# Two transformer layers on one core: the first expert unit's products between the last attention scores, two norms on ScalarE

## The edit

Six things move. The 12 gate and up matmuls of the first unit of each layer are cut into four parts of three, `gate_up_part`, and issued in four slots of step c = 7, into banks that the finished maxima have left; the second unit then waits for the last exponentials in place of the first unit, and the gate and up banks are paired differently. The logits are turned and taken some slots earlier, in another bank. Two normalisations, the first batch element's ahead of layer 1's attention and the second's ahead of the FFN, go from VectorE (subtract, multiply) to ScalarE (scale and bias, with the bias -mean * rstd as a new small VectorE operation). Layer 1's projection weights are split in six pieces after units 7 to 12 in place of two pieces after units 13 and 14. Layer 1's output bias is added one step later on GpSimd.

```diff
-BANK_G, BANK_U, BANK_Y = (0, 1), (2, 3), (4, 5)
+BANK_G, BANK_U, BANK_Y = (0, 2), (1, 3), (4, 5)
-BANK_LOGITS = (0, 7)
+BANK_LOGITS = (T2, 7)
+FIRST_UNIT_AT = ((4, 7, 10, 12), (4, 8, 10, 13))
...
         def weight_piece(n):
...
+            if n == 2 or n >= 7:
+                cols = slice(0, DM) if n == 2 else slice(P * (n - 7), P * (n - 6))
+                return [w[:, :, cols] for w in WO], stage_wo[:, :, cols]
+            cols = slice(GW, 3 * DM) if n == 1 else slice(GW * max(n - 3, 0), GW * (max(n - 3, 0) + 1))
+            return [w[:, :, cols] for w in WQKV], stage_qkv[:, :, cols]
...
# TensorE, attention_step
-                    if c == 7 and u == 6 and layer == 0:
+                    if c == 7 and u == 5 and layer == 0:
                         turn_logits(0)
                     if c == 7 and u == 9:
-                        pe.wait_ge(s1_reduced, 16 * (m + 1))
+                        if layer == 0:
+                            pe.wait_ge(lT_taken, 1)
                         context_to_features(layer, 1, 0)
+                    if c == 7 and u in FIRST_UNIT_AT[layer]:
+                        gate_up_part(FFN_FROM * layer, FIRST_UNIT_AT[layer].index(u))
...
+            def gate_up_part(n, k):
+                half, j = half_of(n), k % CH
+                if k == 0:
+                    pe.wait_ge(we_lo, n + 1)
+                    need(pe, h_done, n - 1)
+                    if n in (0, FFN_FROM):
+                        pe.wait_ge(s1_reduced, 16 * GROUPS * (1 + n // FFN_FROM))
+                        features_there(norm_fill(2 * (n // FFN_FROM) + 1, 0, 1) + 1)
+                    if n in (1, FFN_FROM + 1):
+                        pe.wait_ge(exp_done, 16 * GROUPS * (1 + n // FFN_FROM))
...
+                bank = (BANK_G, BANK_U)[k // CH][n % 2]
+                mm = product(PS[:, bank, :], [w[:, k * P:(k + 1) * P] for w in WE[n % WRING]],
+                             [w[:, j, cols_of(half)] for w in XT], start=(j == 0), stop=(j == CH - 1))
+                if k == 2 * CH - 1:
+                    mm.then_inc(gu_ready, 1)
...
             for n in range(FFN_FROM):
-                gate_up(n)
+                if n:
+                    gate_up(n)
...
# VectorE
+            def shift(l, half):
+                tiles = slice(TPB * half, TPB * (half + 1))
+                dve.wait_ge(rstd_ready, 2 * l + half + 1)
+                dve.scalar_tensor_tensor(SHIFT[:, tiles], MV[:, tiles, 0], -1.0, RSTD[:, tiles], ALU.mult,
+                                         ALU.mult).then_inc(shift_ready, 1)
...
-                if k == norm_at - 1:
+                if k == 3:
                     root(2 * layer + 1, 1)
-                if k == norm_at:
-                    normalise(2 * layer + 1, 1)
+                    if layer:
+                        shift(3, 1)
+                if k == 4 and layer == 0:
+                    normalise(1, 1)
...
                     root(2, 0)
-                if n == 20:
-                    normalise(2, 0)
+                    shift(2, 0)
...
# ScalarE
+            def normalise(l, t):
+                act.wait_ge(shift_ready, l - 1)
+                ins = act.activation(XN[:, t, :], X[:, t, :], ACT.Identity, bias=SHIFT[:, t:t + 1],
+                                     scale=RSTD[:, t:t + 1])
+                if t % TPB == TPB - 1:
+                    ins.then_inc(normed_act, 1)
...
+                if n in (20, 21):
+                    for j in range(2):
+                        normalise(2, 2 * (n - 20) + j)
...
-                if n == 13:
-                    split_weights(3)
-                if n == 14:
-                    split_weights(4)
+                if 7 <= n < 13:
+                    split_weights(n - 4)
...
+                if n == FFN_FROM + 3:
+                    for t in tiles_of(1):
+                        normalise(3, t)
                 second_batch_chain(1, n - FFN_FROM, 4)
...
# GpSimd, attention_step
+                    if c in (1, 2):
+                        add_bias(layer, c - 1)
...
-                if c in (0, 1):
+                if layer == 0 and c in (0, 1):
                     add_bias(layer, c)
```

More of the change, by code:

```diff
@@ L96, in context_bank @@
 def context_bank(half, c):
-    return ((T0, T2), (1, 6))[half][c]
+    return ((T0, T2), (T0, T0))[half][c]
 def project_bank(g, unit):
@@ L147, in two_layers @@
         RSTD = sb("rstd", [P, TILES])
+        SHIFT = sb("shift", [P, TILES])
         stage_w = [sb(f"stage_w{s}", [P, WCOLS]) for s in range(2)]
@@ L190, in two_layers @@
         rstd_ready, normed, normed_pool = sem("rstd_ready"), sem("normed"), sem("normed_pool")
+        shift_ready, normed_act = sem("shift_ready"), sem("normed_act")
         xT_ready, xT_hi_done, xT_lo_done = sem("xT_ready"), sem("xT_hi_done"), sem("xT_lo_done")
@@ L342, in norm_to_features @@
             def norm_to_features(l, half, c):
-                pe.wait_ge(normed if l % 2 == half else normed_pool, l + 1)
+                if l % 2 != half:
+                    pe.wait_ge(normed_pool, l + 1)
+                elif l < 2:
+                    pe.wait_ge(normed, l + 1)
+                else:
+                    pe.wait_ge(normed_act, l - 1)
                 to_features(half, c, norm_bank(l, half, c))
@@ L358, in project_out @@
                     features_there(context_fill(layer, half, 1) + 1)
-                    pe.wait_ge(wsplit_lo, 2 * layer + 2)
+                    pe.wait_ge(wsplit_lo, 8 if layer else 2)
                 for j in range(2):
@@ L375, in project @@
                     else:
-                        pe.wait_ge(wsplit_lo, 3 if layer else 1)
+                        pe.wait_ge(wsplit_lo, 6 if layer else 1)
                 if unit == 1 and j == 0 and i:
@@ L455, in scores @@
                     pe.wait_ge(kT_taken, 4 * g + h + 1)
-                if g == GROUPS and u < 2:
-                    pe.wait_ge(h_done, FFN_FROM - 1 + u)
+                if g == GROUPS and u == 0:
+                    pe.wait_ge(h_done, FFN_FROM - 1)
                 need(pe, s1_reduced, 16 * g + u - 1)
@@ L558, in attention_step @@
                     values(m, TPB - 1)
-            def gate_up(n):
[L561 to L580, removed]
@@ new lines, in gate_up_part @@
+            def gate_up_part(n, k):
[8 more added lines that the diff above has]
+                        pe.wait_ge(exp_done, 16 * GROUPS * (1 + n // FFN_FROM))
+                    if n in (MOE_UNITS, FFN_FROM + FFN_CHUNKS):
+                        features_there(norm_fill(2 * (n // FFN_FROM) + 1, 1, 1) + 1)
+                bank = (BANK_G, BANK_U)[k // CH][n % 2]
[3 more added lines that the diff above has]
+                    mm.then_inc(gu_ready, 1)
@@ L582, in down @@
+            def gate_up(n):
+                for k in range(2 * CH):
+                    gate_up_part(n, k)
             def down(n):
@@ L585, in down @@
                     pe.wait_ge(o_taken, GROUPS)
+                    pe.wait_ge(router_exp, 1)
                 W, H = WE[n % WRING], HR[n % HRING]
@@ L619, in turn_logits @@
                 if half == 0:
-                    pe.wait_ge(s1_reduced, 16 * GROUPS)
+                    pe.wait_ge(mT_taken, 2 * GROUPS)
                 for t in range(TPB):
@@ L637, in second_batch_chain @@
                 if k == 1:
-                    if layer == 0:
-                        pe.wait_ge(lT_taken, 1)
+                    features_there(context_fill(layer, 1, 0) + 1)
                     context_to_features(layer, 1, 1)
@@ L680, in _ @@
             for n in range(FFN_FROM, UNITS):
-                gate_up(n)
+                if n > FFN_FROM:
+                    gate_up(n)
                 if n >= FFN_FROM + 2:
@@ L879, in residual, with second_batch_chain @@
                                       ALU.add).then_inc(resid_done, 1)
-            def second_batch_chain(layer, k, norm_at, last):
+            def second_batch_chain(layer, k, last):
                 if k == 0:
@@ L1046, in _ @@
                     add_down(n - 2)
-                second_batch_chain(0, n, 4, 6)
+                second_batch_chain(0, n, 6)
                 if 10 <= n < 16:
@@ L1070, in _ @@
                 hidden(n)
-                second_batch_chain(1, n - FFN_FROM, 3, 4)
+                second_batch_chain(1, n - FFN_FROM, 4)
                 if n == FFN_FROM + FFN_CHUNKS + 1:
@@ L1141, in attention_step @@
                         take_output(m - 1)
-                    if layer == 0 and c == 7 and u == 4:
+                    if layer == 0 and c == 7 and u == 3:
                         take_logits_t(0)
@@ L1145, in attention_step @@
                         take_kT(m + 1, u - 3)
-                    if layer == 0 and c == 7 and u == 8:
+                    if layer == 0 and c == 7 and u == 6:
                         router_exponentials(0)
@@ L1181, in split_weights @@
                 (hi, _), src = weight_piece(n)
-                if n != 1:
```

(10 more changed lines are left out.)

## The program it belongs to

```python
# x: (2, 512, 256); 16 heads of 16
x = x + attention0(layernorm(x))        # rotary, not causal
x = x + moe(layernorm(x))               # 16 experts, top 4 of 2 groups, plus a shared expert
x = x + attention1(layernorm(x))        # causal
x = x + ffn(layernorm(x))               # 704 wide
# an expert (and a chunk of 128 of the ffn's 704):
#   y = (silu(x @ gate.T) * (x @ up.T)) @ down.T
```

## Where the time went without the edit

| what | value |
|---|---|
| time, median of 3 | 561.37 us |
| profiled execution, its time / its span | 560.81 / 559.1 us |
| TensorE busy | 517.7 us (93%) |
| VectorE / ScalarE / GpSimd busy | 367.4 / 332.1 / 273.3 us |
| mean granted TensorE clock | 0.973 |
| layer 0: step c = 7, then expert units | about 174 to 190 us, 190 to 350 us |
| layer 1: step c = 7, then FFN units | about 480 to 494 us, 494 to 559 us |
| ScalarE copy of 128x512 (h_hi), mean of one | 0.62 us |

### Its profile

How to read it: one execution, slowest core, us unless ns; L and a number is a source line. 1 busy time by engine, 2 the same in 40 slices (tenths; PEclk the granted TensorE clock), 3 DMA queues, 4 the chain that set the end, 5 groups by cost and what they waited for, 6 DMA issues and landing times.

```text
span 559.1 us, 9502 instructions
## 1 busy us (share of the span) xinstructions
PE 517.7 (93%) x3272; PEld 391.2 (70%) x3272; DVE 367.4 (66%) x963; ACT 332.1 (59%) x601; POOL 273.3 (49%) x287
## 2 busy tenths in 40 slices
PE   6889999999989899999899999798899997899995
PEld 6855665567644488888778888576577675568885
DVE  3687777777684567487786455976777776426342
ACT  4147778776677646555354444375677767665441
POOL 8176342432431067579757577343423223346473
PEclk9879999999999999999999999888999999999899
DMA  7200000000100022222232222000000000012122
GB/s 271 103 2 0 2 11 1 1 1 1 58 0 30 0 86 86 85 86 86 84 90 82 86 86 84 30 1 1 1 2 1 1 2 1 2 29 82 60 57 75
DMA packets 10414, 24.69 MB, mean 44 GB/s; under 512 B 1664, under 2 KB 3200, under 8 KB 10368
## 3 DMA queue, kind: packets, MB, share of 16 engines
q1 hardware_dynamic: 10368, 24.10, 13.8%
HBM read 23.04 MB, written 1.05 MB: 43 GB/s over the span
## 4 chain that ended last, share of the span: by engine, by line
PE 74%; DVE 13%; ACT 6%; issue 4%; POOL 2%; DMA 0%; DVEq 0%; ACTq 0%
PE psum L332 13%; PE psum L334 12%; PE psum L333 12%; PE psum L459 10%; PE psum L482 9%; PE psum L469 8%; PE psum L394 5%; DVE maxes L785 2%; ACT probsT L1129 2%; PE psum L338 2%; DVE masked_scores L791 2%; PE psum L630 1%; DVE normed L720 1%; PE psum L446 1%; DVE resid L998 1%
## 5 line engine op out<-in xcount | busy, mean ns | idle before, releaser
L1129 ACT ACTIVATE probsT<-psum 128x512 f32<-128x512 f32 (+3 forms) x256 | 128.7, 520 | 69.6 <-PE psum L469 67.9
L1307 POOL TENSOR_TENSOR we_lo<-stage_w,we_hi 128x768 fp32r<-128x768 f32 x46 | 85.6, 1862 | 86.2 <-ACT we_hi L1194 85.7
L459 PE MATMUL psum<-kT,qT 128*128 128x512 f32 (+3 forms) x256 | 108.6, 429 | 11.8 <-DVE maxes L791 5.2
L785 DVE TENSOR_REDUCE maxes<-psum 128x1 f32<-128x512 f32 x128 | 85.9, 685 | 31.8 <-PE psum L459 30.6
L469 PE MATMUL psum<-qT,kT 128*128 128x512 f32 (+3 forms) x256 | 96.1, 387 | 5.0 <-ACT probsT L1129 4.4
L459 PEld LDWEIGHTS psum<-kT,qT 128*128 128x128 f32 x256 | 50.2, 197 | 48.8 <-DVE maxes L785 23.6
L791 DVE CUSTOM_DVE_ANT_0 masked_scores<-psum,causal_mask 128x128 f32<-128x128 f32 (+3 forms) x128 | 60.8, 486 | 27.8 <-PE psum L459 27.0
L332 PE MATMUL psum<-xT_hi,we_hi 128*128 128x512 f32 x184 | 74.6, 405 | 0.0
L333 PE MATMUL psum<-xT_lo,we_hi 128*128 128x512 f32 x184 | 73.2, 398 | 0.0
L334 PE MATMUL psum<-xT_hi,we_lo 128*128 128x512 f32 x184 | 72.9, 396 | 0.0
L469 PEld LDWEIGHTS psum<-qT,kT 128*128 128x128 f32 x256 | 49.0, 193 | 27.6 <-ACT probsT L1129 14.1
(11 more groups left out here) (142 smaller groups left out, 1048.9 us busy)
## 6 DMA issues: line engine op xcount, KB each, us to landing
stage_w<-in_stream_w SPq DMA_DIRECT2D x46, 384.0 KB, 3.1
stage_qkv<-in_wqkv SPq DMA_DIRECT2D x2, 768.0 KB, 6.5
resid<-in_x SPq DMA_DIRECT2D x2, 512.0 KB, 5.4
out<-resid SPq DMA_DIRECT2D x8, 128.0 KB, 2.0
b_qkv<-in_bqkv SPq DMA_DIRECT2D x2, 384.0 KB, 5.4
stage_wo<-in_wo SPq DMA_DIRECT2D x2, 256.0 KB, 6.7
b_o<-in_bo SPq DMA_DIRECT2D x2, 128.0 KB, 5.6
rope_tables<-in_rope SPq DMA_DIRECT2D x1, 256.0 KB, 8.3
```

The lines of the kernel that those rows point to most:

```text
L459: mm = pe.matmul(PS[:, BANK_S1[u % 2], 0:keys], QT[g % 2][:, h // 2, qt * P:(qt + 1) * P], KT[g % 2][:, h, 0:keys], start=True, stop=True)
L785: dve.tensor_reduce(MX[g % 2][:, h, qt:qt + 1], PS[:, BANK_S1[u % 2], 0:keys], AX.X, ALU.max).then_inc(s1_reduced, 1)
L1129: act.activation(PT[:, u % NRING, q0:SEQ], PS[:, BANK_S2[u % 2], q0:SEQ], ACT.Exp, scale=SCALE).then_inc(exp_done, 1)
L1307: pool.tensor_tensor(WE[n % WRING][1][:, :], stage_w[n % 2][:, :], WE[n % WRING][0][:, :].bitcast(F32), ALU.subtract).then_inc(we_lo, 1)
```

## A guess before measuring

TensorE, busy 93% of the span, was taken as the limit, so only its standstills pay. Gains 2.2 + 1.7 + 1.7 + 1.0 + 0.5 = 7.1 us take 561.4 to 554.3 us; predicted 554.4, range 551.0 to 558.5 us.

## On the chip

New time over old: 0.9866, so faster.

The changed kernel took 553.2 us (median of 4 runs, 552.01 to 555.33), the kernel before 560.57 us on the same chip (median of 4); the ratio is 0.9866, 95% interval 0.9816 to 0.9915. The profiled execution, the longest of the four, took 555.33 us, with a span of 553.6 us.

A forecast was written before the change was run, and what follows sets the result against it.

The forecast's parts named there:

- the bias and the weight pieces: Layer 1's later bias and split weights run on engines with slack; 0.5 us for less crowding of VectorE by GpSimd.
- the two norms: Moving the expert-stage and FFN normalisations to ScalarE removes TensorE's waits and half-clock work: 2.2, 1.7 and 1.7 us.
- the first units: Issuing each layer's first-unit products between the scores of step 7 gains about 0.5 us net per layer, 1 us in all.
- The expert stage: Normalisation ahead of layer 1's attention: two pieces per unit on ScalarE remove TensorE's hold, 1.7 us.
- the FFN: Layer 1's second normalisation, on ScalarE: takes back 2.2 us of TensorE wait and some 1.7 us of half-clock work.
- The step that failed: Layer 1's second normalisation: ScalarE's pieces begin at 513.4, need at most about 2.5 us, end before TensorE asks at 515.9.
- The wait for the weights: Layer 1's third unit starts when GpSimd's weight remainders end, after the first Silu, limiting gain to about 1.1 us per layer.
- the longer last step: The four first-unit parts between the scores lengthen the last step by perhaps 0.5 us per layer.
- The way to the other side: Products delay exponentials 0.7 us at eight places; ScalarE norms and six weight pieces delay Silus as much as freed: near 563 us.

## Review

### Why the prediction held in its total, and where its terms were wrong

The forecast was 554.4 us, by 7.1 us of gain (which gives 554.3); the kernel took 553.2 us, 7.4 us under the 560.57 us of the kernel before on that chip. The total was right, but its terms were off both ways and partly cancelled, so that it came so near is in part luck. Between the profiled executions, 5.5 us apart, the bias and the weight pieces made 3.1 us in place of 0.5, the two norms 4.8 in place of 5.6 and the first units 0.0 in place of 1.0.

- **The main cause was counted as almost nothing.** The forecast said that the later bias and the weight pieces run on engines with slack, and gave both together 0.5 us. Moving layer 1's bias addition on GpSimd is the largest gain of all: with that edit alone the kernel before took 555.88 us, a ratio of 0.9861, where the whole change gives 0.9866; with the bias put back into the changed kernel it took 560.87 us. In the trace, the stretch from the last expert Silu to the output of layer 1's second group fell from 60.52 to 54.72 us, with the edit alone and with all edits alike; 5.2 us of that lie behind the addition. GpSimd did have slack; what mattered was which VectorE step its 2.36 us addition covered. It covered a step on 8 columns that TensorE was waiting for: 2.24 us in place of 0.16, a wait of 1.73 us on TensorE, and then a granted clock of 0.50 (1.2 GHz) in the window from 386 to 388 us. The second batch element's addition held another such step for 2.29 us and TensorE for 1.52 us, at full clock behind it. The two waits make 3.25 us; the windows from 384 to 390 us (granted 0.83, 0.50 and 0.82) make some 1.7 us more, an estimate, together 5.0 of the 5.2 us. With the bias put back the clock fell behind the second wait too (0.50 from 404 to 410 us), and the same stretch took 62.79 us. The Trainium skill (SBUF — State Buffer, Who interferes with whom) says that a VectorE instruction with two SBUF inputs beside a GpSimd instruction that reads SBUF, or one in a mode that uses both ports, is shut out for the whole of a GpSimd instruction that started first, and that one with at most one SBUF input outside those modes is not. The traces agree: the step held for 2.29 us reads two operands in SBUF, while a step with PSUM as one source kept its 0.55 us under the moved addition; in which mode the step of 2.24 us ran, which reads one tensor, no run shows.
- **The six weight pieces cost time.** The same mechanism worked against the change: pieces of 1.0 us filled GpSimd's pause between units, in which VectorE's small routing steps had run, and a step of 0.18 us became 1.88 us. Ten units, Silu 9 to 19, went from 44.91 to 47.59 us. With two pieces again the stretch took 44.96 us (551.62 us in all); with the pieces kept and the routing moved three units on it took 42.87 us (548.23 us in all). The term that was set at 0.5 us of gain for bias and pieces measured 5.80 less 2.68 us, by the stretches.
- **The norms: the mechanism was right, one size was too large.** The expert stage was put at 1.7 us and gave 1.93; the FFN was put at 3.9 us (2.2 of wait, 1.7 of half clock) and gave 2.85. With the norms on VectorE again the kernel took 558.8 us and both stretches had their old lengths. The step that failed was that ScalarE could begin as soon as its own list allowed: it waited 1.26 us for the new four-column `shift`, which VectorE could not finish until GpSimd's 1.84 us remainder ended, so 0.90 us of TensorE's wait stayed. ScalarE's own pieces were not stretched: 1.09 us for two beside a running GpSimd operation. The same section of the Trainium skill says that ScalarE never waits for those ports, and the trace agrees.
- **The first unit between the scores: nearly nothing, less than the 1 us that was forecast.** The forecast was that of 5.6 us of products only about 1 us is won, because the third unit waits for weights that follow the first Silu, and because the parts lengthen the last step by some 0.5 us per layer. The wait for the weights is there after (TensorE waits 0.50 us for the remainder), and the first Silu came 1.06 us sooner behind the last copy, as forecast (1.1 us). What was mis-sized is the longer last step: in layer 1 it grew by 1.34 us, from 7.94 to 9.28 us, so that layer 1 lost 0.27 us (17.66 against 17.39 us) where 0.5 us of gain was forecast. In layer 0 it did not grow by the placement (12.5 us with and without), and layer 0 won 1.0 us where the clock stayed full and 0.3 us where it did not (20.8 and 21.5 against 21.8 us). One thing was missed there: the products had covered ScalarE's copy of the last output. Without them TensorE waits 0.80 us for it, and behind that wait two of five kernels had half clock. With the first unit whole again the kernel took 555.16 us, which the times alone cannot tell from the changed kernel.
- **The way to the other side came in part, by another path.** It was feared that the parts hold back the exponentials by 0.7 us at eight places, and that the ScalarE norms with six weight pieces delay the Silus by as much as they free. Layer 1's last step with its four parts grew by 1.34 us, not by four times 0.7, and layer 0's did not. The six pieces did delay the Silus, by 2.68 us, though not by ScalarE's load: with that load unchanged and only VectorE's routing steps moved, the delay was gone.

One more term was chance: in step 6 of layer 1 the changed kernel's trace has TensorE at half clock from 470 to 476 us, and the stretch took 18.18 us. Across eight kernels it took 16.3 to 18.2 us, in no order that follows the edits. The first stretch, up to the output of group 6 in layer 0, likewise took 177.9 to 179.1 us.

### What to carry to other kernels

Before moving work to an engine that has slack, look at which steps of its neighbour it will lie on: here a long GpSimd operation on SBUF was free over VectorE steps that read PSUM, and dear over a small SBUF-to-SBUF step that TensorE waited for. The sign in the timeline was a step of a few columns that took about 2 us and ended together with a GpSimd operation, and moving the long operation cost nothing. When several edits go in together, measure each one's stretch between the same two instructions; here a weight split that cost 2.6 us was hidden by a bias that gave 5.2 us.

### What the runs showed of the hardware that was not expected

A step's size said little about its cost: VectorE's 128x4 `shift` took 1.76 us and its 128x8 maxima step 2.24 us, until the end of the GpSimd operation that had begun 0.11 and 0.15 us ahead. Where GpSimd's operations followed each other without a pause, as around the weight pieces, VectorE got about one such step in per operation: 0.91 and 1.88 us for two steps of 128x32 that took 0.19 and 0.18 us with the routing moved.

The granted clock after a short gap of TensorE was not the same in kernels with the same code up to there. After a wait of 0.80 us the window from 194 to 196 us was at 0.52 in the changed kernel and at 1.00 in the one with the routing moved, worth 0.7 us (21.47 against 20.79 us). After a wait of 1.52 us for the second bias addition the clock stayed at 1.00 in the kernel before and fell to 0.50 with the bias put back, worth 2.3 us (16.70 against 18.96 us). A difference of about a microsecond between two profiled executions is therefore read only with the clock row beside it.
